# Macaron block (MoE FFN, attention, MoE FFN) on one core: another place for the second FFN's last transposed rows, another order of its shared products, batched one-hot tables

**Profile.** How to read it: one execution, slowest core, us unless ns; L and a number is a source line. 1 busy time by engine, 2 the same in 40 slices (tenths; PEclk the granted TensorE clock), 3 DMA queues, 4 the chain that set the end, 5 groups by cost and what they waited for, 6 DMA issues and landing times.

```text
span 701.8 us, 11217 instructions
## 1 busy us (share of the span) xinstructions
PE 555.3 (79%) x3677; PEld 369.1 (53%) x3716; DVE 502.0 (72%) x1129; ACT 229.9 (33%) x457; POOL 322.9 (46%) x296
## 2 busy tenths in 40 slices
PE   2576877649999999629879999887989999999700
PEld 1243333227777777415466747443337777777400
DVE  3888899985767777479796546279935777677566
ACT  1345645242233322113324525352333322333100
POOL 0453344375777775304121230434558677776300
PEclk9899998869999999859989999999999999999955
DMA  8874600034444420073110101010015454521098
GB/s 325 312 285 162 267 1 1 0 122 148 163 153 150 171 105 17 19 282 123 57 61 1 61 1 60 16 46 1 0 31 163 150 177 143 181 91 33 2 368 348
DMA packets 35555, 84.16 MB, mean 120 GB/s; under 512 B 8618, under 2 KB 8746, under 8 KB 34352
## 3 DMA queue, kind: packets, MB, share of 16 engines
q0 software_dynamic: 15040, 33.60, 14.6%
q1 hardware_dynamic: 13408, 37.13, 14.4%
q10 hardware_dynamic: 7056, 12.74, 4.8%
HBM read 61.92 MB, written 37.22 MB: 141 GB/s over the span
## 4 chain that ended last, share of the span: by engine, by line
PE 58%; DVE 19%; DMA 7%; issue 5%; ACT 4%; POOL 4%; another core or an unknown queue 3%; SPq 0%; ACTq 0%; POOLq 0%; DVEq 0%
PE bank L622 16%; PE bank L852 6%; PE bank L848 6%; PE bank L849 6%; PE bank L829 6%; DVE w L955 2%; DVE st L964 2%; DMA work<-y_d 2%; PE bank L748 2%; DMA xT<-y_d 2%; PE bank L790 2%; PE bank L782 2%; DVE x L938 2%; PE bank L867 2%
## 5 line engine op out<-in xcount | busy, mean ns | idle before, releaser
L373 POOL DMA_INDIRECT y_d<-xT,sidx x94 | 95.0, 1011 | 59.0 <-DVE xT L1194 54.0
L367 POOL DMA_INDIRECT work<-xn_d,gidx x94 | 98.1, 1044 | 37.7 <-issue 26.1
L622 PE MATMUL bank<-xT,sw 128*128 128x512 f16 x384 | 92.8, 403 | 5.8 <-ACT shared L480 3.6
L849 PE MATMUL bank<-w,xT 128*128 x376 | 88.0, 274 | 0.0
L848 PE MATMUL bank<-w,xT 128*128 x376 | 88.0, 274 | 0.0
L551 ACT ACTIVATE xT<-bank 128x128 f32<-128x128 f32 x94 | 26.1, 278 | 169.0 <-PE bank L852 169.0
L1173 DVE TENSOR_TENSOR xT<-xT,bank 128x128 f32<-128x128 f32 x94 | 27.1, 288 | 75.3 <-ACT xT L551 75.3
L342 POOL TENSOR_TENSOR rstd<-veps,mhalf 128x4 f32<-128x4 f32 x12 | 13.4, 1120 | 145.9 <-DVE veps L973 145.9
L622 PE MATMUL bank<-w,work 128*128 x282 | 76.2, 379 | 1.6
L1185 DVE TENSOR_TENSOR xT<-bank,xT 128x512 f16<-128x512 f32 x94 | 63.9, 681 | 7.5 <-ACT xT L557 7.5
L622 PEld LDWEIGHTS bank<-xT,sw 128*128 128x128 f16 x384 | 38.7, 103 | 55.2 <-issue 11.7
(11 more groups left out here) (174 smaller groups left out, 1108.4 us busy)
## 6 DMA issues: line engine op xcount, KB each, us to landing
w<-w_in SPq DMA_DIRECT2D x7, 1024.0 KB, 6.8
xT<-y_d SPq DMA_DIRECT2D x14, 512.0 KB, 8.9
xn_d<-xn ACTq DMA_DIRECT2D x22, 256.0 KB, 2.0
shared<-y_d SPq DMA_DIRECT2D x10, 512.0 KB, 4.7
x<-x_in SPq DMA_DIRECT2D x4, 1024.0 KB, 12.7
work<-y_d SPq DMA_DIRECT2D x8, 512.0 KB, 10.5
out<-x ACTq DMA_DIRECT2D x16, 256.0 KB, 5.5
w<-w_in SPq DMA_DIRECT2D x1, 3584.0 KB, 11.5
```

The source lines that it names most:

```text
L367: pool.indirect_dma_start(xg[:, s, :], None, xn_d[l][:, :], bass.IndirectOffsetOnAxis(ap=gidx[:, b:b + 1], axis=0), bounds_check=last_toke ...
L373: pool.indirect_dma_start(y_d[l][:, :], bass.IndirectOffsetOnAxis(ap=sidx[:, b:b + 1], axis=0), yo[:, s, :], None, bounds_check=last_resul ...
L622: ins = pe.matmul(o, lhs(l_part), rhs(r_part), start=start and l_part + r_part == 0, stop=stop and l_part == 1)
L849: pe.matmul(o, xgT[:, r, c, 0, :], weights(c, 1), start=False, stop=False)
```

**Starting point.**

| what | value |
|---|---|
| time, median of 3 runs | 704.87 us (704.27 to 705.49) |
| the profiled execution: time, span | 704.12 us, 701.8 us |
| busy PE, DVE, ACT, POOL | 555.3, 502.0, 229.9, 322.9 us |
| share of the chain that ended last: PE, DVE, DMA | 58%, 19%, 7% |
| moved by DMA | 84.16 MB |

**Task.**

```python
def ffn(x):                                   # T = 2048, D = 512, 16 experts, top 2
    scores = softmax(x @ router_w + router_b) + router_bias
    # best 2 of 4 groups of experts, then best 2 experts among them
    for e in range(16):
        h = silu(x @ ew1[e] + eb1[e]) * (x @ ew2[e] + eb2[e])      # inner width 128
        y += gate[:, e] * (h @ ew3[e] + eb3[e])
    z = silu(x @ sw1 + sb1) * (x @ sw2 + sb2) @ sw3 + sb3          # shared, inner width 256
    return y + z
x = x + 0.5 * ffn(layernorm(x))
x = x + attention(layernorm(x))               # one head of 128
x = x + 0.5 * ffn(layernorm(x))
```

**Patch.** Group 3's transposed rows of the second FFN go to a stretch of `work` that attention used, and their normalized rows into four slots of their own, so they are filled beside the gate and up products of the first group computed. The shared products of the second FFN run in the order 1, 3, 2, and group 0's come behind the expert blocks on TensorE, ScalarE and GpSimd; in ScalarE's program they stand ahead of the output stores. The router's exponentials come before the down products' copies of the first group, `prefix` between group 3's gate/up and down products, `table` behind group 2's down products. `combine` takes groups 1 to 3 first and waits for group 0's shared sums before the last four tiles; it uses 8 load buffers in turn, not 13. In both FFNs the one-hot tables are made by 3 instructions for each half of the 32 columns, not by 64 small ones.

```diff
-        XT_SLOT = {("f0", g): g % 3 for g in range(G)} | {("a", g): 2 for g in range(G)} | {("f1", g): g % 3 for g in range(G)}
+        last_xT = work[:, 2048:4096].bitcast(F16).rearrange("p (c v n) -> p c v n", c=KC, v=2)
+        def halves_of(kind, g):
+            return last_xT if (kind, g) == ("f1", G - 1) else xTp[:, XT_SLOT[kind, g], :, :, :]
+        XT_SLOT = {("f0", g): g % 3 for g in range(G)} | {("a", g): 2 for g in range(G)} | {("f1", g): g for g in range(G - 1)}
...
-        XN_AT = [j % len(xn_slots) if j < NT else j % 2 for j in range(GT * len(LN_ORDER))]
+        XN_AT = [j % 7 if j < NT else j % 2 for j in range(GT * (len(LN_ORDER) - 1))] + [0, 1, 6, 7]
...
-        SH = lambda l, g: l * G + g
+        TURN = [[0, 1, 2, 3], [1, 3, 2, 0]]
+        SH = lambda l, g: l * G + TURN[l].index(g)
+        BEFORE = [G, G - 1]
+        TILES = [[GT * g + i for g in sorted(TURN[l][:BEFORE[l]]) + TURN[l][BEFORE[l]:] for i in range(GT)] for l in range(2)]
...
-        YIN_AT = [0, 1, 2, 3, 6, 7, 4, 5] + [0, 1, 6, 7] * 2 + [t % len(yin) for t in range(NT)]
+        YIN_AT = [0, 1, 2, 3, 6, 7, 4, 5] + [0, 1, 6, 7] * 2 + [2, 6, 7, 8, 9, 10, 11, 12] * 2
...
-                    sp.wait_ge(zadd_s, NT * (l + 1))
+                    sp.wait_ge(zadd_s, NT * l + GT * BEFORE[l])
...
     # GpSimd
-                early = g == G - 1
+                early = u == l * G + BEFORE[l] - 1
...
-            for g in range(G):
+            for g in TURN[1][:BEFORE[1]]:
                 shared_part(1, g)
             experts(1)
+            for g in TURN[1][BEFORE[1]:]:
+                shared_part(1, g)
...
     # ScalarE
+            last_rows = [[("f1", 3, 0)], [("f1", 3, 1), ("f1", 3, 2)], [("f1", 3, 3)], []]
...
                 high_part(1)
+                if between:
+                    between(l)
                 spread(2 * SF - 1)
...
-            shared_part(1, 0, (), [("f1", 3, i) for i in range(GT)])
-            router_exp(1)
-            for g in range(1, G):
+            shared_part(1, 1, beside=last_rows, between=router_exp)
+            for g in TURN[1][1:BEFORE[1]]:
                 shared_part(1, g)
             experts(1)
-
-            for t in range(NT):
-                act.wait_ge(comb_s, NT + t + 1)
+            for g in TURN[1][BEFORE[1]:]:
+                shared_part(1, g)
+
+            for m, t in enumerate(TILES[1]):
+                act.wait_ge(comb_s, NT + m + 1)
                 act.dma_start(out[t * P:(t + 1) * P, :], x[:, t, :]).then_inc(out_s, 16)
...
     # TensorE
+                        if u == 2 * G - 1 and i == 0:
+                            pe.wait_ge(yo_s, 2 * NB)
...
-                    if n % 4 == 0:
-                        pe.wait_ge(onehot_s, l * TOPK * NT + n + 4)
+                    if n % NT == 0:
+                        pe.wait_ge(onehot_s, l * TOPK + n // NT + 1)
...
-            shared_part(1, 0, (), [("f1", 3, i) for i in range(GT)])
-            shared_part(1, 1)
-            prefix(1)
+            shared_part(1, 1, beside=last_rows)
+            shared_part(1, 3, between=prefix)
             shared_part(1, 2)
-            shared_part(1, 3, between=table)
+            table(1)
             experts(1)
+            shared_part(1, 0)
...
     # VectorE
-            def combine(l, t):
-
-                n = l * NT + t
+            def combine(l, m):
+
+                n, t = l * NT + m, TILES[l][m]
+                if n == NT + GT * BEFORE[1]:
+                    ve.wait_ge(zadd_s, 2 * NT)
...
+                if l:
+                    ve.wait_ge(gu_s, (SH(1, G - 1) + 1) * 2 * SF)
...
-                for n in range(NK):
-                    ve.tensor_scalar(ohr[:, n, :], cnt16[:, :], r_f[:, n:n + 1], None, ALU.is_equal)
-                    ve.tensor_scalar(obv[:, n, :], cnt16[:, 0:NBP], b_f[:, n:n + 1], kc(C_TK + n, 1), ALU.is_equal, ALU.mult).then_inc(onehot_s, 1)
+                shb = [P, NT, NBP]
+                for k in range(TOPK):
+                    half = slice(k * NT, (k + 1) * NT)
+                    ve.tensor_tensor(ohr[:, half, :], cnt16[:, :].unsqueeze(1).to_broadcast([P, NT, P]),
+                                     r_h[:, half].unsqueeze(2).to_broadcast([P, NT, P]), ALU.is_equal)
+                    settle(ve.tensor_tensor(obv[:, half, :], cnt16[:, 0:NBP].unsqueeze(1).to_broadcast(shb),
+                                            b_h[:, half].unsqueeze(2).to_broadcast(shb), ALU.is_equal))
+                    ve.tensor_tensor(obv[:, half, :], obv[:, half, :], kc(C_TK + k * NT, NT).unsqueeze(2).to_broadcast(shb), ALU.mult).then_inc(onehot_s, 1)
...
-            for i in range(GT):
-                normalize("f1", G - 1, i)
-                if i:
-                    low_part("f1", G - 1, i - 1)
-            low_part("f1", G - 1, GT - 1)
+            for i in range(GT):
+                normalize("f1", G - 1, i)
+            for i in range(GT):
+                low_part("f1", G - 1, i)
```

More of the change, by code:

```diff
@@ L137, in macaron_kernel @@
         slot_f = r32[0]
-        r_f, b_f = r32[1:3]
+        r_h, b_h = (a.bitcast(F16)[:, 0:TOPK * NT] for a in r32[1:3])
         slot_i, r_i, b_i = (a.bitcast(I32) for a in r32[3:6])
@@ L150, in macaron_kernel @@
         e_hT = work[:, 5632:5888].bitcast(F16).rearrange("p (s v n) -> p s v n", s=2, v=2)
-        xn_slots = [xn[:, n, :] for n in range(2)] + [work[:, 2048 + n * D:2048 + (n + 1) * D] for n in range(5)]
+        xn_slots = [xn[:, n, :] for n in range(2)] + [work[:, 2048 + n * D:2048 + (n + 1) * D] for n in range(6)]
         ident = keep[:, C_ID:C_ID + P]
@@ L174, in macaron_kernel @@
         xn_s = sem("xn_ready")
-        xn_out = [sem(f"xn_stored{n}") for n in range(7)]
+        xn_out = [sem(f"xn_stored{n}") for n in range(8)]
         tr_s = sem("transposed")
@@ L292, in _, with load_results @@
         def _(sp):
-            def load_results(l, t):
-                n = l * NT + t
-                if t == 0:
+            def load_results(l, m):
+                n, t = l * NT + m, TILES[l][m]
+                if m == 0:
                     for s in range(RING):
                         sp.wait_ge(put_s[s], ring_base(l + 1, s))
-                    sp.wait_ge(zadd_s, NT * (l + 1))
+                    sp.wait_ge(zadd_s, NT * l + GT * BEFORE[l])
                 before = [m for m in range(n) if YIN_AT[m] == YIN_AT[n]]
@@ L378, in rows_ready @@
                 for s in range(len(xn_slots)):
-                    pool.wait_ge(xn_out[s], 16 * stores_from(s, range(NT) if l == 0 else range(len(XN_AT))))
+                    if stores_from(s, range(NT) if l == 0 else range(len(XN_AT))):
+                        pool.wait_ge(xn_out[s], 16 * stores_from(s, range(NT) if l == 0 else range(len(XN_AT))))
             def experts(l):
@@ L449, in copy_T @@
                     dst = pT[:, i % 2, :, :]
-                else:
-                    dst = xT[:, XT_SLOT[kind, g], :, i * P:(i + 1) * P]
-                if kind in ("f0", "f1"):
-                    dst = xTp[:, XT_SLOT[kind, g], :, 0, i * P:(i + 1) * P]
+                elif kind == "a":
+                    dst = xT[:, XT_SLOT[kind, g], :, i * P:(i + 1) * P]
+                else:
+                    dst = halves_of(kind, g)[:, :, 0, i * P:(i + 1) * P]
                 if kind in ("f0", "f1"):
@@ L459, in copy_T, with shared_part @@
                 nc.scalar.activation(dst, bank[k % 2][:, :].rearrange("p (c n) -> p c n", c=KC), ACT.Copy).then_inc(trc_s, 1)
-            def shared_part(l, g, beside_gate_up=(), beside_down=()):
+            last_rows = [[("f1", 3, 0)], [("f1", 3, 1), ("f1", 3, 2)], [("f1", 3, 3)], []]
+            def shared_part(l, g, beside_gate_up=(), beside_down=(), beside=None, between=None):
                 u = SH(l, g)
@@ L486, in shared_part @@
                         nc.scalar.activation(sh_u, bank[4][:, :], ACT.Identity, bias=keep[:, C_SB2 + f:C_SB2 + f + 1]).then_inc(shact_s, 1)
-                    for tile in share(beside_gate_up, m):
+                    for tile in beside[m] if beside else share(beside_gate_up, m):
                         copy_T(*tile)
@@ L499, in shared_part @@
                         act.wait_ge(zadd_s, n - 1)
+                    if n == NT:
+                        act.wait_ge(xn_out[7], 16 * stores_from(7, range(len(XN_AT))))
                     nc.scalar.activation(sh_z[:, i % 2, :], bank[5 + n % 3][:, :], ACT.Copy, scale=0.5 / (WS * WS)).then_inc(zc_s, 1)
@@ L641, in router @@
                 o = bank[2][:, t * 2 * E:(t + 1) * 2 * E]
-                tokens = xTp[:, XT_SLOT[kind, g], :, :, i * P:(i + 1) * P]
+                tokens = halves_of(kind, g)[:, :, :, i * P:(i + 1) * P]
                 both = lambda c: pe.matmul(o, tokens[:, c, 0, :], rw[:, c, :, :].rearrange("p v n -> p (v n)"), start=(c == 0),
@@ L663, in flush, with shared_part @@
                     router(*waiting.pop(0))
-            def shared_part(l, g, beside_gate_up=(), beside_down=(), between=None):
```

(27 more changed lines are left out.)

**Outcome.** Run time went down by 2.4%.

The kernel after takes 687.3 us (median of 4 runs, 686.09 to 688.53) against 704.57 us (median of 4, 702.88 to 705.49) for the kernel before: ratio 0.9758, 95% interval 0.9732 to 0.9783. That is 17.3 us less. The profiled execution has a span of 685.3 us, against 701.8.

What follows compares the result with a forecast made beforehand. The prediction took TensorE's order of work to set the time between attention and the second FFN's expert blocks, and one-hot tables on VectorE to hold the first FFN. Sum: 704.9 - 14 - 6.5 + 1 = 685 us, range 679 to 692.

Steps and rivals of the forecast that it cites:

- Three groups instead of four on TensorE ahead of the blocks: Second FFN, first gate/up product to first expert block: 88.9 us would fall to 74 or 75, a gain of 14.
- prefix with the wait for the chosen experts: Second FFN, TensorE ahead of the expert blocks: prefix and a short wait for the chosen experts would add 5 us.
- The table behind all down products: Second FFN: the way from table through indices and gather to the first product, 11.8 us before, would be exposed at 9.5.
- The new one-hot tables: First FFN, VectorE: six new operations would take 8 or 9 us; later weight parts and first block move up 6 or 7.
- The last stretch: Behind the last block: same bytes, group 0's products about 20 us, stores issued later; adds 1 us, at worst 6.
- The strongest way to a slower kernel: Group 0's products and late stores lengthen the end by 20 us, exposed table path costs 5 more: 710 us; slower 0.03.
- its two large terms: The forecast gains of 14 us ahead of the second FFN's expert blocks and 6.5 us from the first FFN's one-hot tables.

**Why the prediction was right, and which terms were off.**

The prediction said 685 us, with a range of 679 to 692; the kernel took 687.3, 17.3 us less than before. The main cause of the gain is that group 0's shared products of the second FFN left the path between attention and the expert blocks, where TensorE sets the time, for the last stretch, where transfers set it. With that one step undone, group 0 ahead of the blocks again and all else kept, the kernel took 700.24 us, 12.9 us more; 12.5 of them lie between the table and the first block.

- *Three groups instead of four on TensorE ahead of the blocks, 88.9 us down to 74 or 75, a gain of 14.* The mechanism held; the gain was 11.9 us (77.0 us). The term that was too small is prefix with the wait for the chosen experts, put at 5 us. In the kernel before the two took 5.2 us (3.5 of waiting, 1.7 of prefix products); now they took 8.4 (6.1 and 2.3). The logits came 8.3 us sooner behind the first gate/up product than before (449.22 - 433.67 = 15.6 us against 23.9), but TensorE had some 18 us of work between them and prefix in either kernel, and the routing from logits to prefix took 24.1 us, not 21.7. Of these 2.4 us, 1.7 are VectorE's longer wait for the router's exponentials, which ScalarE now makes behind the last gate/up copy of the first group and an ACT_TABLE_LOAD of 1.28 us (at 451.75; in the kernel before it ran at 461.57, ahead of the logits). The wait stands in the bracket, in the kernel before and then in the kernel after:

```profile
465.02 0.42 DVE L1082 TENSOR_REDUCE s<-work 128x16 f32<-128x256 f32 x1 [0.48 <-ACT work L546]
```

```profile
453.49 0.42 DVE L1107 TENSOR_REDUCE s<-work 128x16 f32<-128x256 f32 x1 [2.14 <-ACT work L564]
```

GpSimd also holds the routing up: beside its adds of the first group, four of VectorE's small operations took 2.9 us more than elsewhere. The kernel before has such operations as well (1.48 us at 478.47 for one that takes 0.42 elsewhere), so this explains the wait's size more than its growth. With these adds and those of the next group cut to 8 columns the wait fell to 2.6 us and the time to 684.37; the 2.14 us for the exponentials stayed. No run moved the exponentials alone.

- *The table behind all down products exposes its way to the first block, put at 9.5 us.* It was 10.0. This is what the change gives back: with the table between gate/up and down products of the same group, the waits for gathers fell from 6.9 to 1.7 us and the kernel took 681.47 us, 5.8 less.
- *The new one-hot tables take 8 or 9 us, which moves the first FFN's blocks up by 6 or 7.* Too optimistic. The six operations took 11.1 us (122.14 to 133.2), since three of the four 768-element ones ran beside GpSimd and took 1.9 us, not 0.95. The stretch shortened by 4.05 us, and the tables alone in the kernel before brought 3.0 us (1.8 to 4.2). In the second FFN they bring nothing by themselves: there the old tables, too, were ready ahead of TensorE. The first block of the first FFN began 5.35 us earlier in the profile of the kernel after; 1.5 us of that was there before the tables began, and with the tables alone VectorE reached them 1.0 us later than before. With group 0 ahead of the blocks, and the same first FFN as in the kernel after, the first block began only 3.25 us earlier than before. So some 2 us of the 5.35 are not shown to belong to the change.
- *The last stretch grows by 1 us, at worst 6, as the bytes stay the same and stores come late.* It did not grow: 39.9 us before and 40.0 after, at 315 GB/s. Without group 0's work there the kernel took 688.96 us, no less than with it. VectorE's combine was held up beside GpSimd (below) and the stores began only once ScalarE was through, at 665.95, but loads filled that time: 363 to 387 GB/s from 650.3 to 665.3.
- *The strongest way to a slower kernel, group 0's 20 us laid open at the end,* did not come about: that the stretch has room for it is what the kernel without group 0 shows.

The parts add up: 3.0 us for the tables alone and 12.9 for the deferral make 15.9 of 17.3, with a spread of 1 to 2 us on each. The total came nearer to the prediction than its two large terms did: the gains of 14 and 6.5 us measured 11.9 and 3.0, some 15 together, and the 2 us ahead of the first FFN's blocks that no run ties to the change bring that near 17.3. To that extent the total was lucky. The kernel with the new tables and the early logits but with group 0 ahead of the blocks (0.9947 of the time before) cannot be told from the tables alone (0.9957). So the early logits did not pay by themselves; whether the deferral would pay as much without them was not tried.

**What to carry to other kernels.**

Work that only the end of the result needs is worth moving from a stretch that its engine bounds into one that transfers bound: here 18 us of TensorE work vanished under 40 us of loads and stores, and the gain was about that work less the 7 us wait for gathers that it would have covered. Look at once for what the moved work used to hide, and put the step with the long latency ahead of independent work. Before pricing a VectorE operation by its elements, see what GpSimd does at that time.

**What the runs showed of the hardware.**

VectorE and GpSimd held each other up, by about 1 us an operation here. A combine operation of VectorE (128x512 float32) took 0.75 us alone and 1.63 to 1.75 us beside GpSimd's adds behind the last block; those adds took 1.7 us each there. In the tables of the second FFN both sides lost: GpSimd's four adds took 10.15 us, against 5.31 beside the routing. The timeline of the kernel after, behind the last block:

```profile
661.70 6.76 POOL L369 TENSOR_TENSOR x<-x,work 128x512 f32<-128x512 f32 x4 [1.37 <-ACT work L518]
...
665.70 1.63 DVE L963 SCALAR_TENSOR_TENSOR x<-work,gates,x 128x512 f32<-128x512 f32 x1
667.26 1.75 DVE L961 SCALAR_TENSOR_TENSOR x<-work,gates,x 128x512 f32<-128x512 f32 x1
669.04 0.75 DVE L963 SCALAR_TENSOR_TENSOR x<-work,gates,x 128x512 f32<-128x512 f32 x1
```

The Trainium skill, page "SBUF — State Buffer", section "SBUF: two separate sides", says that VectorE operations with two inputs in SBUF and GpSimd operations that read SBUF take a shared pair of ports as an exclusive lock, for a whole instruction, and that the other side blocks. The trace agrees: 1.63 to 1.75 us with GpSimd's adds, 0.75 without.

The exposed wait also cost clock. In the kernel after, by stretch (columns as above), TensorE idles behind the table and then makes the first block's transposes and gate/up products at a granted clock of 0.50, the lower level:

```profile
501.50:507.30 5.80, 0.20 (x8) 0.09 (x4) 4.56 (x12) 0.60 (x1) 4.02 (x4) 0.73 0.13 45
507.30:513.40 6.10, 4.85 (x21) 3.40 (x22) 1.38 (x2) 1.68 (x3) 5.71 (x5) 0.50 0.39 97
```

In the kernel before the same work ran at 1.00 (524 to 534 us), straight behind the down products. With the table ahead of the down products, where TensorE waited 1.7 us and not 6.9, the stretch from the first block's transposes on (501.7 to 508.0 us) had 0.73.
